# Expert weights on another queue, and a finer cut of the last sum, in an embedding, attention and mixture-of-experts tower

## The chip, the cores and the metric

The kernel runs on one core of one Trainium2 chip. The metric is device time in microseconds (us) from launch to end. The kernel before was timed in three runs.

## The reference

Sixteen sequences of 128 tokens (2048 tokens, width 128, float32) pass through three layers:

```python
h = tok_ref(x, ...)                          # token + position + masked row/column embedding, layer norm
h = h + attn_ref(layernorm(h), ...)          # 8 heads of 16, softmax, projection, residual, layer norm
h = h + ffn_ref(layernorm(h), ...)           # the experts
# ffn_ref, on xt of shape (2048, 128): 8 groups of 8 experts
c1 = top-2 of xt @ g1, softmax over the two          # group weights
c2 = top-2 inside each group, softmax over the two   # expert weights
hid = relu(xt @ W1[g, e] + b1[g, e])                 # 128 -> 256
y   = hid @ W2[g, e] + b2[g, e]                      # 256 -> 128
out = sum over g, e of c1[g] * c2[g, e] * y
```

Only 2 groups x 2 experts = 4 experts have a weight other than zero for a token, so the kernel computes 4 x 2048 rows, sorted by expert, not 64 x 2048.

## The kernel before

**Stages.** The five engines run programs of their own and meet at semaphores. Embedding and loading of weights come first, then attention batch by batch (16 batches of 128 tokens, in groups of CH = 4), with the router's work woven in. The router gives each token four picks, and GpSimd (POOL) scatters a copy of the token's row for each pick into a DRAM tensor `dispatched_rows`, which has a region for each expert (`dispatch`, L497 to L504; 64 indirect DMAs).

**The expert loop.** A table, made on VectorE (L1450 to L1477), lists tiles of 128 rows of one expert each, in expert order. There are NT = 128 entries, a part of which is padding. For each tile n the engines do this:
- SyncE (SP) loads the tile's 128 rows into slot n mod 16 of `x_t` (`rows_in`, L359 to L363). From tile 16 on it first waits until the output of tile n - 16 is stored.
- TensorE (PE) transposes it (`tile_in`, L764), multiplies by W1 (`tile_up`, L768) and by W2 (`tile_down`, L776). It runs ahead by stages: the transposition of tile n + 2 and the first product of tile n + 1 stand in its program before the second product of tile n (`tiles`, L796 to L802).
- ScalarE (ACT) copies the tile's W1 and bias out of `experts` into a ring of four (`w1_copy`, L1029) and applies one half of the relu. VectorE (DVE) does the other half, copies the transposed rows, and scales the output by the pick's weight (`outputs`, L1495 to L1500).
- POOL scatters the 128 output rows to `expert_outputs` in DRAM with one indirect DMA (L527), in tile order. Padding rows are out of bounds and are left out.

The first 16 tiles stand apart (`tiles(0, False)`); the rest is a hardware loop of 16 tiles per turn. Between them PE (L825) and ACT (L1066) wait for `experts_late`.

**Late weights.** `experts` holds W1, b1 and W2 of all 64 experts in SBUF. The last LATE = 9 experts share their place with `payload`, the rows that the dispatch DMAs read, so their weights are loaded only when the dispatch is over: four DMAs (`weights_in`, L313 to L318, called at L1025) on ACT's own DMA queue, of 128, 128, 1024 and 1024 KB.

**Row loads and padding on SP.** Before the loop SP writes 16 pads (128 zero rows behind the rows of one expert each) to `dispatched_rows`; ACT writes 8 more. SP then waits for the dispatch and goes through PADS = 8 groups of 8 tiles (L375 to L388). In groups 0 to 4 each row load is followed by the pad of a later expert; each group begins with two register loads. After these come the groups without pads and a loop for the remaining tiles.

**The end.** When all outputs are stored (L394), SP reads them back in four DMAs of four batches each (L396), 1 MB apiece, into `y_in`, which lies over `experts`. DVE has meanwhile added the b2 term (`biases`, L1480). It then adds the four picks of a token one after the other to `h`, 128x512 per instruction, each waiting for the one before (L1526 to L1536). ACT stores each piece as it is summed (L1074 to L1078), in four DMAs of 256 KB.

Of the kernel before, what the change touches and what calls it, by code (L numbers as in the profile page):

```python
# [37 lines left out]
def tower_kernel(nc, x, token_table, pos_table, row_table, col_table, w_spatial, tok_gamma, tok_beta,  # L38
                 W_q, W_k, W_v, W_o, attn_gamma, attn_beta, g1, g2, W1, b1, W2, b2, out):
    B, T = x.shape  # L40
# [10 lines left out]
    G = g1.shape[1]  # L51
    E = g2.shape[2]
    NE = G * E
# [3 lines left out]
    P = 128  # L57
    N = B * T
# [15 lines left out]
    PADS = NE // PR  # L74
    LATE = 9
    assert T == P and D == P and FC == 2

# [3 lines left out]
    with ExitStack() as ctx:  # L81
# [119 lines left out]

        y_in = experts[:].rearrange("p e w -> p (e w)")[:, 0:N * PICKS].rearrange("p (c n) -> p c n", c=NCH)

# [120 lines left out]
        def _(sp):  # L324
# [50 lines left out]
            for k in range(PADS):  # L375
                lo = k * PR % RING
                if k == 2:
                    sp.wait_ge(s("padded_third"), 16 * PR)
                if 2 <= k < PADS - 1:

                    sp.wait_ge(s(f"padded{k % 2}"), 16 * PR * (k // 2))
                sp.load(row_regs[lo:lo + PR], tab_r[0:1, k * PR:(k + 1) * PR])
                if k + 3 < PADS:
                    sp.load(pad_regs, pad_at[0:1, (k + 3) * PR:(k + 4) * PR])
                for r in range(PR):
                    rows_in(k * PR // RING, lo + r)
                    if k + 3 < PADS:
                        pad(r, f"padded{k % 2}")  # L388
            with sp.Fori(NE // RING, NT // RING) as it:
                sp.load(row_regs, tab_r[0:1, bass.ds(it * RING, RING)])  # L390
                for r in range(RING):
                    rows_in(it, r)

            for r in range(RING):  # L394
                sp.wait_ge(s(f"y_stored{r}"), 16 * (NT // RING))
            for c in range(NCH):  # L396
                sp.dma_start(y_in[:, c, :].rearrange("p (q n) -> p q n", q=CH),
                             y_rows[c * CH * P * PICKS:(c + 1) * CH * P * PICKS, :].rearrange(
                                 "(q p j) d -> p q (j d)", j=PICKS, q=CH)).then_inc(s(f"y_in{c}"), 16)


        @block.gpsimd
        def _(pool):
# [18 lines left out]
            for k in range(3):  # L422
                pool.wait_ge(s("third_set"), 6)
                nc.gpsimd.memset(same_third[32 * k:32 * k + 32, 32 * k:32 * k + 32], 1.0
                                 ).then_inc(s("seq_consts"), 1)
            pool.wait_ge(s("seq_consts"), 3)
            for k in range(3):
                nc.gpsimd.affine_select(out=pick_seq[:], in_=pick_seq[:], compare_op=ALU.not_equal, fill=1.0,
                                        base=-32 * k, pattern=[[-1, B]], channel_multiplier=1
                                        ).then_inc(s("pick_set"), 1)  # L430
                pool.wait_ge(s("pick_set"), k + 1)
            nc.gpsimd.memset(rc_T[:], 0.0).then_inc(s("rc_zero"), 1)

            pool.wait_ge(s("max_set"), 1)
            for i in range(HQ):
                for g in range(HB):
# [29 lines left out]
                             ).then_inc(s("v_zero"), 1)  # L466
            nc.gpsimd.memset(neg_max[:], 0.0).then_inc(s("neg_zero"), 1)

# [65 lines left out]
        def _(pe):  # L534
# [12 lines left out]

            pe.wait_ge(s("seq_consts"), 3)
            for c in range(NCH):
# [286 lines left out]
        def _(act):  # L836
# [186 lines left out]
            for k in range(2):  # L1023
                act.wait_ge(s(f"dispatched{k}"), 16 * PICKS * sum(ROUTED[k::2]))
            for g in range((NE - LATE) // E, G):  # L1025
                weights_in(act, g, max(0, NE - LATE - g * E), E, "experts_late")
            nc.scalar.copy(experts[:, NE - LATE:NE, FF:FF + FC], b1_late[:]).then_inc(s("b1_late_here"), 1)
# [45 lines left out]

            for c in range(NCH):  # L1074
                act.wait_ge(s("summed"), c + 1)
                act.dma_start(out[c * CH:(c + 1) * CH].rearrange("q p d -> p q d"), h[:, c * CH:(c + 1) * CH, :]
                              ).then_inc(s("stored"), 16)
            act.wait_ge(s("stored"), 16 * NCH)  # L1078


        @block.vector
        def _(dve):
# [74 lines left out]
            for k, most in ((1, MAX_H - 1), (2, MAX_W - 1)):  # L1157
                part = slice(32 * k, 32 * k + 32)
                tk.then(V.scalar_tensor_tensor(codes[part, :], fl[k][part, :], float(most), fl[4][part, :], ALU.min,
                                               ALU.add))  # L1160
            dve.wait_ge(s("pick_set"), 3)
            for c in range(NCH):
# [96 lines left out]
            def maxima(b, half):  # L1259
                if b == 0:  # L1260
                    dve.wait_ge(s("neg_zero"), 1)
                dve.wait_ge(s("scores"), b + 1)
                V.tensor_reduce(neg_max[:, b % 2, 64 * half:64 * half + 64].rearrange("p (i u) -> p i u", u=32)[:, :, 0:HB],  # L1263
                                scores[:, 2 * half:2 * half + 2, 0:256].rearrange("p i (g t) -> p i g t", g=HB),
                                AX_X, ALU.max, negate=True).then_inc(s("neg_max"), 1)
# [258 lines left out]
            for c in range(NCH):  # L1524
                biases(c)
            for c in range(NCH):  # L1526
                dve.wait_ge(s("bias_added"), NCH)
                dve.wait_ge(s(f"y_in{c}"), 16)
                fin.start()
                picks = y_in[:, c, :].rearrange("p (q j d) -> p q j d", q=CH, j=PICKS)  # L1530
                hc = h[:, c * CH:(c + 1) * CH, :]
                for j in range(PICKS):
# [31 lines left out]
```

## Time and profile before

| | |
|---|---|
| three runs | 417.94 us median, 416.78 to 419.03 |
| the profiled execution's own time | 418.39 us |
| its span | 416.6 us |
| mean granted TensorE clock | 0.822 of full speed |
| busy: PE, DVE, POOL, ACT | 278.7, 263.4, 219.7, 163.7 us |

The span is 1.8 us shorter than the execution's own time. The page cuts the span into 40 slices of 10.4 us; digits are tenths of a slice in which the engine was busy, PEclk is the granted clock in tenths, and DMA is the mean busy share of the 16 DMA engines.

```profile
PE   2363877877887785032003999898998989897800
DVE  3999663465966967637001777687876767674137
ACT  2002344674583562230002556455654645452100
POOL 7211000010077478677780677777777777777700
PEclk9995599988988958555555999999999999998655
DMA  2699950000011011010759665553333333221077
```

Slices 1 to 5 are the embedding and the loading of weights, up to slice 19 follow attention and routing, slices 20 to 22 the dispatch and its end, 23 to 38 the expert loop, and the last two the read-back, the sum and the store.

### The profile page before, as it was taken

The page shows a single profiled execution, that of the slowest core. Times are in us where ns is not written, and L with a number is a line of the kernel's source. Part 1 is how long each engine was busy: PE and PEld are TensorE (multiplying, and loading weights), DVE is VectorE, ACT ScalarE, POOL GpSimd, SP SyncE. Part 2 cuts the span into 40 slices and gives each one's busy share as a digit, 9 for nine tenths or more (in the row PEclk, how much of TensorE's full clock was granted, in tenths as well). Part 3 has the DMA queues.
Part 4 walks back from the last instruction along what each step waited for, and adds up shares of the span by engine and source line. Part 5 has one row for each costly group of instructions (what it writes and reads, how often), then busy time and mean ns, then how long its engine had stood idle before and what let it go on. Part 6 is the DMA issues. An engine that isn't in the chain of part 4 may idle for free.

```text
span 416.6 us, 9247 instructions
## 1 busy us (share of the span) xinstructions
PE 278.7 (67%) x2414; PEld 230.6 (55%) x2415; DVE 263.4 (63%) x897; ACT 163.7 (39%) x457; POOL 219.7 (53%) x271
## 2 busy tenths in 40 slices
PE   2363877877887785032003999898998989897800
PEld 1151545655655553021003989798987979886600
DVE  3999663465966967637001777687876767674137
ACT  2002344674583562230002556455654645452100
POOL 7211000010077478677780677777777777777700
PEclk9995599988988958555555999999999999998655
DMA  2699950000011011010759665553333333221077
GB/s 51 201 350 349 352 174 1 2 2 2 2 54 52 2 54 53 26 52 32 160 114 312 132 140 129 121 130 92 85 87 88 91 84 90 66 51 21 0 270 234
DMA packets 57976, 44.85 MB, mean 108 GB/s; under 512 B 9101, under 2 KB 53737, under 8 KB 57945
## 3 DMA queue, kind: packets, MB, share of 16 engines
q1 hardware_dynamic: 46168, 31.97, 28.4%
q0 software_dynamic: 6144, 8.56, 7.0%
q10 hardware_dynamic: 5632, 3.95, 3.2%
q8 instruction: 14, 0.23, 0.2%
q14 instruction: 18, 0.14, 0.1%
HBM read 30.46 MB, written 18.16 MB: 117 GB/s over the span
## 4 chain that ended last, share of the span: by engine, by line
PE 32%; DVE 23%; issue 13%; SPq 11%; DMA 8%; POOL 7%; ACT 5%; POOLq 0%; ACTq 0%; DVEq 0%
PE scores L773 4%; DVE stage_area L1263 4%; SPq L363 4%; PE routed L783 4%; POOL dispatched_rows L502 3%; PE context L783 3%; SPq L357 3%; POOL expert_outputs L527 3%; DMA stage_area<-dispatched_rows 3%; DMA expert_outputs<-stage_area 3%; DVE h L1533 2%; PE scores L766 2%; PE scores L618 2%; PE turned L773 2%; PE projected L773 2%
## 5 line engine op out<-in xcount | busy, mean ns | idle before, releaser
L527 POOL DMA_INDIRECT expert_outputs<-stage_area x128 | 125.9, 983 | 51.1 <-issue 26.9
L502 POOL DMA_INDIRECT dispatched_rows<-experts,pick_row x64 | 62.7, 980 | 49.9 <-DVE experts L1408 31.6
L1043 ACT ACTIVATE stage_area<-scores,stage_area 128x128 f32<-128x128 f32 x128 | 47.0, 367 | 70.5 <-PE scores L773 69.0
L766 PE MATMUL scores<-ident,stage_area 128*128 128x128 f32 x128 | 37.8, 295 | 37.1 <-DMA stage_area<-dispatched_rows 30.8
L1488 DVE COPY stage_area<-scores 128x128 f32<-128x128 f32 x128 | 36.1, 282 | 35.7 <-PE scores L766 35.4
L773 PE MATMUL scores<-stage_area 128*128 128x128 f32 x256 | 54.5, 295 | 0.0
L1036 ACT COPY stage_area<-experts 128x258 f32 x128 | 50.8, 398 | 8.4 <-DVE stage_area L1492 7.1
L766 PEld LDWEIGHTS scores<-ident,stage_area 128*128 128x128 f32 x128 | 18.6, 145 | 43.6 <-issue 31.1
L773 PEld LDWEIGHTS scores<-stage_area 128*128 128x128 f32 x256 | 41.3, 201 | 1.1
L783 PE MATMUL routed<-experts,stage_area 128*128 x256 | 40.2, 281 | 0.3 <-ACT stage_area L1043 0.2
L783 PE MATMUL context<-experts,stage_area 128*128 x256 | 40.0, 280 | 0.0
L474 POOL TENSOR_TENSOR h<-h,bet_a 128x512 f32<-128x512 f32 x4 | 5.4, 1344 | 58.1 <-ACT stage_area L902 58.1
L783 PEld LDWEIGHTS routed<-experts,stage_area 128*128 128x128 f32 x256 | 34.5, 195 | 0.9 <-issue 0.9
L783 PEld LDWEIGHTS context<-experts,stage_area 128*128 128x128 f32 x256 | 34.5, 196 | 0.2 <-issue 0.2
L1263 DVE TENSOR_REDUCE stage_area<-scores 128x4 f32<-128x512 f32 x32 | 20.6, 684 | 21.7 <-PE scores L618 21.6
L1499 DVE TENSOR_SCALAR stage_area<-routed,stage_area 128x128 f32<-128x128 f32 x64 | 22.4, 351 | 11.7 <-PE routed L783 10.0
L1499 DVE TENSOR_SCALAR stage_area<-context,stage_area 128x128 f32<-128x128 f32 x64 | 22.5, 351 | 11.2 <-PE context L783 10.1
L1492 DVE TENSOR_SCALAR stage_area<-turned,stage_area 128x128 f32<-128x128 f32 x64 | 22.4, 350 | 7.3 <-PE turned L773 6.5
L773 PE MATMUL turned<-stage_area 128*128 128x128 f32 x128 | 26.3, 287 | 0.0
L773 PE MATMUL projected<-stage_area 128*128 128x128 f32 x128 | 26.3, 288 | 0.0
L1492 DVE TENSOR_SCALAR stage_area<-projected,stage_area 128x128 f32<-128x128 f32 x64 | 22.4, 350 | 4.4 <-PE projected L773 3.5
L882 ACT ACTIVATE stage_area<-scores 128x512 f32<-128x512 f32 x32 | 17.3, 590 | 10.7 <-PE scores L633 10.7
(225 smaller groups left out, 527.5 us busy)
## 6 DMA issues: line engine op xcount, KB each, us to landing
experts<-in_L_ffn_W_dram SPq DMA_DIRECT2D x12, 1024.0 KB, 11.8
stage_area<-dispatched_rows SPq DMA_DIRECT2D x128, 66.0 KB, 2.0
experts<-expert_outputs SPq DMA_DIRECT2D x4, 1024.0 KB, 9.1
dispatched_rows<-pad_rows SPq DMA_DIRECT2D x57, 66.0 KB, 3.8
experts<-in_L_ffn_W_dram ACTq DMA_DIRECT2D x2, 1024.0 KB, 8.3
expert_outputs<-stage_area POOLq DMA_INDIRECT x128, 2.2
experts<-in_L_ffn_W_dram SPq DMA_DIRECT2D x2, 896.0 KB, 12.0
dispatched_rows<-experts,pick_row POOLq DMA_INDIRECT x64, 2.3
```

The source lines that it names most:

```text
L502: nc.gpsimd.indirect_dma_start(x_rows, bass.IndirectOffsetOnAxis(ap=pick_row[:, c % 2, q, j:j + 1], axis=0), payload[:, c % 2, q, j, :], N ...
L527: nc.gpsimd.indirect_dma_start(y_rows, bass.IndirectOffsetOnAxis(ap=x_t[:, r, D:D + 1].bitcast(U32), axis=0), y_t[:, r, :], None, bounds_c ...
L766: nc.tensor.transpose(x_bank[r % 2][:, 0:128], x_t[:, r, 0:D], ident[:]).then_inc(s("xT_t_ps"), 1)
L773: nc.tensor.matmul(h_bank[k][r % 2][:, 0:128], w1[:, k, :], xT_t[:, r % 2, :], start=True, stop=True).then_inc(s(f"h_ps{k}"), 1)
L783: ins = nc.tensor.matmul(y_bank[r % 2][:, 0:128], hT_t[:, r % 2, k, :], w2[:, k, :], start=(k == 0), stop=(k == FC - 1))
L882: nc.scalar.activation(probsT[:, b % 2, 2 * half:2 * half + 2, :, :].rearrange("p i g t -> p i (g t)"), scores[:, 2 * half:2 * half + 2, 2 ...
L1036: nc.scalar.copy(w_now[:, r % W_BUFS, :], experts[:, bass.ds(e, 1), 0:FF + FC].squeeze(1)).then_inc(s("w1_now"), 1)
L1043: nc.scalar.activation(hT_t[:, r % 2, 0, :], h_bank[0][r % 2][:, 0:128], ACT.Relu, bias=w_now[:, r % W_BUFS, FF:FF + 1]).then_inc(s("hT0"), 1)
L1263: V.tensor_reduce(neg_max[:, b % 2, 64 * half:64 * half + 64].rearrange("p (i u) -> p i u", u=32)[:, :, 0:HB], scores[:, 2 * half:2 * half ...
L1488: V.tensor_copy(xT_t[:, r % 2, :], x_bank[r % 2][:, 0:128]).then_inc(s("xT_t"), 1)
L1492: V.tensor_scalar(hT_t[:, r % 2, 1, :], h_bank[1][r % 2][:, 0:128], w_now[:, r % W_BUFS, FF + 1:FF + 2], 0.0, ALU.add, ALU.max).then_inc(s ...
L1499: V.tensor_scalar(y_t[:, r, :], y_bank[r % 2][:, 0:128], x_t[:, r, D + 1:D + 2], None, ALU.mult).then_inc(s(f"y_tile{r % 2}"), 1)
```

## The change

1. The four DMAs of the late weights leave ACT's program and are issued by SP, on SP's DMA queue, after row load and pad 15, ahead of the register loads for tile 16. What waits for them is as before.
2. The read-back, the sum and the store at the end go in six pieces of 4, 4, 4, 2, 1 and 1 batches, where there were four of 4. The same bytes are read, added and stored. DVE's wait for the b2 terms stands once ahead of the loop.
3. Three semaphores of the set-up (`seq_consts`, `pick_set`, `neg_zero`) are merged into others (`third_set`, `v_zero`) with counts that mark the same points, which gives the two new pieces of the read-back semaphores of their own.

```diff
+    SUMMED = ((0, 4), (4, 8), (8, 12), (12, 14), (14, 15), (15, 16))
...
-        y_in = experts[:].rearrange("p e w -> p (e w)")[:, 0:N * PICKS].rearrange("p (c n) -> p c n", c=NCH)
+        y_in = experts[:].rearrange("p e w -> p (e w)")[:, 0:N * PICKS].rearrange("p (b n) -> p b n", b=B)
...
                     rows_in(k * PR // RING, lo + r)
                     if k + 3 < PADS:
                         pad(r, f"padded{k % 2}")
+                if k == 1:
+                    for g in range((NE - LATE) // E, G):
+                        weights_in(sp, g, max(0, NE - LATE - g * E), E, "experts_late")
...
-            for c in range(NCH):
-                sp.dma_start(y_in[:, c, :].rearrange("p (q n) -> p q n", q=CH),
-                             y_rows[c * CH * P * PICKS:(c + 1) * CH * P * PICKS, :].rearrange(
-                                 "(q p j) d -> p q (j d)", j=PICKS, q=CH)).then_inc(s(f"y_in{c}"), 16)
+            for c, (lo, hi) in enumerate(SUMMED):
+                sp.dma_start(y_in[:, lo:hi, :], y_rows[lo * P * PICKS:hi * P * PICKS, :].rearrange(
+                    "(q p j) d -> p q (j d)", j=PICKS, q=hi - lo)).then_inc(s(f"y_in{c}"), 16)
...
-            for g in range((NE - LATE) // E, G):
-                weights_in(act, g, max(0, NE - LATE - g * E), E, "experts_late")
             nc.scalar.copy(experts[:, NE - LATE:NE, FF:FF + FC], b1_late[:]).then_inc(s("b1_late_here"), 1)
...
-            for c in range(NCH):
+            for c, (lo, hi) in enumerate(SUMMED):
                 act.wait_ge(s("summed"), c + 1)
-                act.dma_start(out[c * CH:(c + 1) * CH].rearrange("q p d -> p q d"), h[:, c * CH:(c + 1) * CH, :]
-                              ).then_inc(s("stored"), 16)
-            act.wait_ge(s("stored"), 16 * NCH)
+                act.dma_start(out[lo:hi].rearrange("q p d -> p q d"), h[:, lo:hi, :]).then_inc(s("stored"), 16)
+            act.wait_ge(s("stored"), 16 * len(SUMMED))
...
-            for c in range(NCH):
-                dve.wait_ge(s("bias_added"), NCH)
+            dve.wait_ge(s("bias_added"), NCH)
+            for c, (lo, hi) in enumerate(SUMMED):
                 dve.wait_ge(s(f"y_in{c}"), 16)
                 fin.start()
-                picks = y_in[:, c, :].rearrange("p (q j d) -> p q j d", q=CH, j=PICKS)
-                hc = h[:, c * CH:(c + 1) * CH, :]
+                picks = y_in[:, lo:hi, :].rearrange("p q (j d) -> p q j d", j=PICKS)
+                hc = h[:, lo:hi, :]
                 for j in range(PICKS):
                     ins = V.tensor_tensor(hc, hc, picks[:, :, j, :], ALU.add)
                     if j < PICKS - 1:
```

## Rows read from the trace of the kernel before

**Rows 1.** The page's costliest group: busy, mean ns of one | idle before, releaser.

```profile
L527 POOL DMA_INDIRECT expert_outputs<-stage_area x128 | 125.9, 983 | 51.1 <-issue 26.9
```

**Rows 2.** Timeline of POOL: start, duration, instruction [idle before <-releaser]. Tiles 0, 1, 127.

```profile
230.43 1.01 POOL L527 DMA_INDIRECT expert_outputs<-stage_area  x1 [11.75 <-DVE stage_area L1499]
232.32 0.99 POOL L527 DMA_INDIRECT expert_outputs<-stage_area  x1 [0.89 <-DVE stage_area L1499]
...
394.63 0.98 POOL L527 DMA_INDIRECT expert_outputs<-stage_area  x1 [0.30 <-issue]
```

**Rows 3.** Timeline of all engines, loop start: late weights, row loads, transpositions, outputs.

```profile
216.84 0.36 ACTq L315 DMA_DIRECT2D experts<-in_L_ffn_W_dram  x1
...
218.09 0.37 SPq L363 DMA_DIRECT2D stage_area<-dispatched_rows  x1
218.20 0.60 ACTq L317 DMA_DIRECT2D experts<-in_L_ffn_W_dram  x1
...
220.44 0.35 SPq L363 DMA_DIRECT2D stage_area<-dispatched_rows  x1
...
227.04 0.45 PE L766 MATMUL scores<-ident,stage_area 128*128 128x128 f32 x1 [0.15 <-issue]
...
229.26 0.35 DVE L1499 TENSOR_SCALAR stage_area<-routed,stage_area 128x128 f32<-128x128 f32 x1 [0.50 <-PE routed L783]
```

**Rows 4.** Issue to landing: all 128 row loads (L363); late W2 loads (L317, ACTq).

```profile
DMA to landing us min/median/max: 1.8/2.0/6.3
...
DMA to landing us min/median/max: 2.2/6.2/10.2
```

**Rows 5.** SP's queue at the kernel's start: a 1 MB weight; pad of 66 KB (L351).

```profile
41.42 2.86 SPq L317 DMA_DIRECT2D experts<-in_L_ffn_W_dram  x1
...
DMA to landing us min/median/max: 9.4/9.4/9.4
```

**Rows 6.** Chain: SP at pad 15 and row 16. Timelines: row 34, tile 34.

```profile
236.23 0.33 SPq L357
...
238.13 0.35 SPq L363
...
262.79 0.36 SPq L363 DMA_DIRECT2D stage_area<-dispatched_rows  x1
...
266.29 0.32 PE L766 MATMUL scores<-ident,stage_area 128*128 128x128 f32 x1 [1.24 <-DMA stage_area<-dispatched_rows]
```

**Rows 7.** Timeline of PE: transpositions of tiles 4, 16 and 18.

```profile
230.93 0.38 PE L766 MATMUL scores<-ident,stage_area 128*128 128x128 f32 x1
...
243.39 0.27 PE L766 MATMUL scores<-ident,stage_area 128*128 128x128 f32 x1
...
246.53 0.32 PE L766 MATMUL scores<-ident,stage_area 128*128 128x128 f32 x1 [0.64 <-issue]
```

**Rows 8.** Stretches (last numbers: granted clock, DMA share, GB/s), and PE between them.

```profile
230.00:240.00 10.00, 10.00 (x85) 10.00 (x84) 8.06 (x27) 6.16 (x19) 6.92 (x7) 0.94 0.61 137
...
377.59 0.33 PE L766 MATMUL scores<-ident,stage_area 128*128 128x128 f32 x1 [1.89 <-DMA stage_area<-dispatched_rows]
...
380.00:381.00 1.00, 1.00 (x6) 1.00 (x6) 0.55 (x3) 0.37 (x1) 0.70 (x2) 0.50 0.02 1
```

**Rows 9.** The end: read-backs and sum in the timeline; landings of the read-backs (L397).

```profile
396.81 2.40 SPq L397 DMA_DIRECT2D experts<-expert_outputs  x4
402.66 11.21 DVE L1533 TENSOR_TENSOR h<-h,experts 128x512 f32<-128x512 f32 x16 [5.19 <-DMA experts<-expert_outputs]
...
DMA to landing us min/median/max: 5.8/9.1/12.5
```

**Rows 10.** Groups of VectorE by form: additions and products on 256 and 128 columns.

```profile
L1378 DVE TENSOR_TENSOR wide<-one_hot,routed 128x256 f32<-128x256 bf16 x8 | 3.0, 415 | 2.2 <-PE routed L700 2.2
...
L1391 DVE TENSOR_TENSOR wide<-pair_vals,one_hot 128x128 f32<-128x128 f32 x8 | 2.1, 304 | 0.1
```

**Rows 11.** Issue to landing of the last store (L1076), issued at 413.9.

```profile
DMA to landing us min/median/max: 2.3/2.3/2.3
```

More of the change, by code:

```diff
@@ L424, in _ @@
                 nc.gpsimd.memset(same_third[32 * k:32 * k + 32, 32 * k:32 * k + 32], 1.0
-                                 ).then_inc(s("seq_consts"), 1)
-            pool.wait_ge(s("seq_consts"), 3)
+                                 ).then_inc(s("third_set"), 1)
+            pool.wait_ge(s("third_set"), 9)
             for k in range(3):
@@ L429, in _ @@
                                         base=-32 * k, pattern=[[-1, B]], channel_multiplier=1
-                                        ).then_inc(s("pick_set"), 1)
-                pool.wait_ge(s("pick_set"), k + 1)
+                                        ).then_inc(s("third_set"), 1)
+                pool.wait_ge(s("third_set"), 10 + k)
             nc.gpsimd.memset(rc_T[:], 0.0).then_inc(s("rc_zero"), 1)
@@ L466, in _ @@
                              ).then_inc(s("v_zero"), 1)
-            nc.gpsimd.memset(neg_max[:], 0.0).then_inc(s("neg_zero"), 1)
+            nc.gpsimd.memset(neg_max[:], 0.0).then_inc(s("v_zero"), 1)
             comb = Steps(pool, "combine_steps")
@@ L546, in _ @@
                              ).then_inc(s("table_proj"), 1)
-            pe.wait_ge(s("seq_consts"), 3)
+            pe.wait_ge(s("third_set"), 9)
             for c in range(NCH):
@@ L1160, in _ @@
                                                ALU.add))
-            dve.wait_ge(s("pick_set"), 3)
+            dve.wait_ge(s("third_set"), 12)
             for c in range(NCH):
@@ L1260, in maxima @@
                 if b == 0:
-                    dve.wait_ge(s("neg_zero"), 1)
+                    dve.wait_ge(s("v_zero"), 3)
                 dve.wait_ge(s("scores"), b + 1)
```

## The prediction, made before the changed kernel ran

> **What bounds the kernel now.** I read the page's costliest groups first, then POOL's timeline through the expert loop, then all engines at its two ends. The costliest group is POOL's scatter [rows 1]: 128 of them, 0.98 us each, and the idle time before them is to a large part "issue", time in which POOL waits for nobody. Its timeline says the same more sharply [rows 2]: from tile 1 at 232.32 to tile 127 at 394.63 there are 126 steps in 162.31 us, 1.288 us each, which is 0.98 busy and 0.30 issue. No step between them is longer. So the loop is POOL's, from the second scatter to the last, and the kernel ends when POOL began plus 128 steps, plus the tail. Everything else in the loop (PE at about 1.04 us a tile once its clock is up, the row loads) counts only where it starves POOL.
>
> The loop's start is set by data [rows 3]. SP issues row 0 at 218.09, just as ACT has put 2.25 MB of late weights on its own queue (216.84 to 218.80). The reader is to see the gap between row 2's issue at 220.44 and its transposition at 227.04. A row load lands in 2.0 us in the median, but up to 6.3 here, beside the weights, whose last DMA needs 10.2 [rows 4]. After that the path is fixed: transposition of tile 2, output of tile 0 on DVE 2.22 later, scatter 1.17 after that.
>
> The tail begins when the last scatter has landed: SP's four read-backs, then DVE [rows 9].
>
> **The change, part by part.** The semaphore merges and the single b2 wait keep the same points in the same programs; I cost them at nothing.
>
> *Start of the loop.* The weights leave the DMA engines free from 218 on. Row 2 then lands at 220.44 + 2.0 = 222.45, and tile 2 is transposed about 4.55 us earlier than at 227.04. ACT gets its 1.96 us of issue back too, so its copies of W1 are there in time. First scatter 230.43 - 4.5 = 225.9, second 227.8, then 1.288 each: tile 13 at 243.3, and POOL is ready for tile 14 at 244.55. If the pads alone slow the rows (landing up to 6.3), this gain shrinks towards nothing; at 1.8 us it is 4.7.
>
> *The same weights later.* SP ends pad 15 at 236.56 [rows 6]. The four issues, 1.96 us as on ACT [rows 3], follow, and row 16, which went out at 238.13, goes out at 240.1. SP has 2.25 MB in front of it in the same queue. What that means is seen at the kernel's start [rows 5]: with 1 MB weights ahead of it, SP can issue one only every 2.9 us, and a pad of 66 KB that stood behind such weights landed 9.4 us after its issue, where 66 KB alone need about 2. So row 16 lands when the weights have passed. They begin to flow some 1.5 us after the first issue at 236.6 (below the 1.8 that a whole row needs, [rows 4]), take 2.25 x 2.9 = 6.5 us, some 0.8 more because POOL's scatters and pad 15 share the engines, and row 16 itself some 0.5: the estimate is 246.0. Its bounds: 244.7 if nothing shares; 248.1 if the last weight needs the 10.2 us of before from its issue at 237.9.
>
> Who waits for row 16? PE transposes tile 16 ahead of the second product of tile 14, in program order, so tiles 14 and 15 are held with it. PE would have come there at about 239 and idles 6 to 7 us. After an idle time of only 1.89 us the granted clock was at 0.5 (1.2 GHz of 2.4) a little later, with PE busy again [rows 8]; at that level a tile takes (230.93 - 227.04) / 2 = 1.94 us, against (243.39 - 230.93) / 12 = 1.04 at full clock [rows 3, 7]. At the loop's start the half clock lasted until 231.2 (0.94 over the stretch from 230 to 240 is 1.2 us at half), 4.2 us after tile 2. I take that here too. Tile 14: 246.0 + 2.2 + 1.2 = 249.4 on POOL, where before it stood at 232.32 + 13 x 1.288 = 249.06. Tile 16 needs tile 18's transposition, at 246.0 + 2 x 1.94 + 0.9 for the entry into the hardware loop (1.07 in the trace: 246.53 against 243.39 + 2 x 1.04), which is 250.8. From there to the scatter 2.6 us, since the clock is coming up (3.4 at half clock, by the first tile, with the DVE-to-POOL part of 1.17 fixed): 253.4, against 232.32 + 15 x 1.288 = 251.64. After that POOL is the slower one again. The loop ends 1.8 us later than before. With the bounds for row 16 this is +0.5 to +3.9. The 4.5 us of the start are lost in POOL's wait ahead of tile 14.
>
> SP's own lateness of 2.0 us stays as well. Row 34 went out at 262.79 and its tile was transposed at 266.29 [rows 6]; 2.0 later and with 2.6 to the scatter of tile 32 that is 270.9. POOL was at tile 32 at 232.32 + 31 x 1.288 = 272.25, and will be at 274.0. So this is covered now, but only by 1.35 us against the old schedule.
>
> *The tail.* DVE's sixteen additions of 128x512 run without a break: 11.21 us for 16, each piece of four 2.79 [rows 9]. The read-backs land at 402.6 and then every 2.7 us, the last at 398.3 + 12.5 = 410.8, just ahead of DVE's need at 411.0. Landing and adding are thus level, and the first piece, which starts DVE, is as large as before. The last four batches took DVE 2.86 us. Cut in 2, 1, 1 they are 12 instructions instead of 4: four of 256 columns at 0.415 + 0.02 and eight of 128 at 0.30 + 0.02 [rows 10], less 0.08 where no wait lies between pieces: 1.66 + 1.2 + 1.26 = 4.1 us, 1.25 more. The last store has 64 KB in place of 256. The 256 KB needed 2.3 us [rows 11], 66 KB row loads 1.8 to 2.0 [rows 4]: I take 1.9, a gain of 0.4 (0 to 0.5). The tail is 0.85 us longer, within +0.5 to +1.4.
>
> **Sum.** 418.39 + 1.8 + 0.85 = 421.0 for this execution. It was 0.45 above the median of the runs, so the forecast is 420.6 against 417.94, slower by 0.6%.
>
> **Rivals.**
>
> *The rows are not held.* Only the issue moves: row 16 goes out at 240.1 and lands in 2 to 2.5 us, and the weights come in beside it. Then POOL keeps its early start until SP's later rows catch it, at tile 32: 270.9 in place of 272.25, a gain of 1.35. With the tail this gives 417.94 - 1.35 + 0.85 = 417.4, not slower. It speaks for it that on two queues rows and weights did flow side by side [rows 4]; against it is the pad behind the weights [rows 5]. It decides by the time of tile 16's transposition: at half clock the loop comes out even if that stands at 244.3, at full clock if at 246. The Trainium skill, "DMA: Bandwidth & Descriptors", section "Issuing engines are not separate DMA queues", has a rule that would lead here: DMAs from different engines run on the same 16 engines and interleave, so that the choice of the issuing engine saves only its time to issue. The same page, "Queues, rings and completion order", has each ring consumed in order, and turns between the rings of SP and ACT; by that the move to SP's queue is what puts rows behind weights. The pad at 9.4 us agrees with the second, and I give the first the smaller chance.
>
> *The queue fills.* SP's issue of a 1 MB weight took 2.86 us where the queue was full [rows 5]. If rows, pads and weights together fill it, or the weights need the full 10.2 us, tile 16 comes at 248.1, the loop ends 3.9 later, and the time is 417.94 + 3.9 + 0.85 = 422.7. Against it: only 2.25 MB stand there, and the first two 1 MB weights were not held.
>
> *The finer tail pays.* If DVE really follows the landings, it ends one small piece after the last one: 410.8 + 1.3 = 412.1, where it was 413.87, and with the shorter store this is 2.2 less in place of 0.85 more. With the loop at +1.8 the time is 417.5. Against it: the 11.21 us for 16 additions leave no room for a wait.
>
> **How the numbers follow.** Forecast 0.55, rows not held 0.20, queue full 0.13, tail pays 0.12. A measurement of this kernel tells about 0.5% (2.1 us) from no change; the limits are 415.85 and 420.03. Slower gets most of the forecast's share and all of the full queue's, less what lies under 420.03: 0.53. Same gets the rest of the forecast and most of the two rivals at 417.4 and 417.5: 0.38. Faster needs two of the gains at once, 0.09. The range, 417.2 to 422.9, reaches from the two lower rivals to the full queue.
>
> **What would show it.** Start: tile 2 transposed near 222.5, first scatter near 226. Hold: SP's weights at 236.6, tile 16's transposition near 246 with a PE idle time of 6 to 7 us before it, POOL idle some 5 us before tile 14, granted clock 0.5 for some 4 us after. Loop: last scatter near 396.4. Tail: DVE busy 12.5 us without a break, in 24 additions; last store landing in 1.9. I am wrong if row 16 lands before the weights, if the clock stays up, or if DVE waits between pieces.

## The result and the profile after

The changed kernel is slower by 1.2%: 422.95 us in the median of 4 runs (420.76 to 424.17) against 417.76 (416.78 to 419.03), ratio 1.0117 with a 95% interval of 1.0065 to 1.0169. The direction and the main wait were forecast; the forecast size, 2.7 us (420.6 against 417.94), was about half of the 5.2 that came.

First, SP and POOL at the start of the loop, from the timeline of the changed kernel (start, duration, instruction, idle time before it; the columns of [rows 2]). SP's row loads are L364 here, its weights L316 and L318, POOL's scatters L530.

```profile
218.23 0.37 SPq L364 DMA_DIRECT2D stage_area<-dispatched_rows  x1
...
226.36 1.01 POOL L530 DMA_INDIRECT expert_outputs<-stage_area  x1 [7.55 <-DVE stage_area L1499]
...
236.32 1.25 SPq L316 DMA_DIRECT2D experts<-in_L_ffn_W_dram  x1
237.63 0.43 SPq L318 DMA_DIRECT2D experts<-in_L_ffn_W_dram  x1
238.11 0.43 SPq L316 DMA_DIRECT2D experts<-in_L_ffn_W_dram  x1
238.58 0.58 SPq L318 DMA_DIRECT2D experts<-in_L_ffn_W_dram  x1
241.03 0.36 SPq L364 DMA_DIRECT2D stage_area<-dispatched_rows  x1
...
252.46 0.98 POOL L530 DMA_INDIRECT expert_outputs<-stage_area  x1 [7.70 <-DVE stage_area L1499]
...
256.31 0.98 POOL L530 DMA_INDIRECT expert_outputs<-stage_area  x1 [0.95 <-DVE stage_area L1499]
...
399.34 0.98 POOL L530 DMA_INDIRECT expert_outputs<-stage_area  x1 [0.30 <-issue]
```

The loop starts 8.1 us after SP's first row load, where it took 12.3 before (230.43 - 218.09, [rows 2, 3]). Then, ahead of tile 14, POOL stands still for 7.70 us. This is the only long gap between tile 1 and tile 127; before, there was none. The chain of waits names the cause, and the timeline of PE shows what came after it.

```profile
241.03 8.04 DMA stage_area<-dispatched_rows
```

```profile
249.11 0.47 PE L769 MATMUL scores<-ident,stage_area 128*128 128x128 f32 x1 [9.08 <-DMA stage_area<-dispatched_rows]
251.09 0.42 PE L769 MATMUL scores<-ident,stage_area 128*128 128x128 f32 x1
253.01 0.42 PE L769 MATMUL scores<-ident,stage_area 128*128 128x128 f32 x1
254.93 0.32 PE L769 MATMUL scores<-ident,stage_area 128*128 128x128 f32 x1
256.00 0.27 PE L769 MATMUL scores<-ident,stage_area 128*128 128x128 f32 x1
```

Row 16 needed 8.04 us from issue to landing, against 2.0 in the median of before [rows 4]. PE waited 9.08 us for it, and then ran three tiles at 1.94 us each, (254.93 - 249.11) / 3, before it was back at 1.07. Stretches of PE and of the DMA engines (columns of [rows 8]) show the clock fall during the idle time:

```profile
238.00:240.00 2.00, 1.96 (x16) 1.62 (x14) 1.63 (x6) 0.94 (x3) 1.39 (x3) 1.00 0.67 180
...
242.00:244.00 2.00, 0.00 (x0) 0.00 (x0) 0.00 (x0) 0.00 (x0) 1.39 (x3) 1.00 1.01 341
244.00:246.00 2.00, 0.00 (x0) 0.00 (x0) 0.00 (x0) 0.00 (x0) 0.76 (x1) 0.69 1.07 351
246.00:248.00 2.00, 0.00 (x0) 0.00 (x0) 0.00 (x0) 0.00 (x0) 0.00 (x0) 0.50 1.10 349
...
254.00:256.00 2.00, 2.00 (x15) 2.00 (x14) 1.15 (x4) 1.04 (x4) 0.98 (x1) 0.75 0.67 136
```

PE's column, the first after the length of the stretch, is empty while the DMA engines are full (1.0 and more) at 341 to 351 GB/s. The granted clock falls from 1.0 (2.4 GHz) to 0.5 (1.2 GHz) at about 244.8 (0.69 over the stretch from 244 to 246), when PE has been idle since 240.0, and comes back at about 255.0 (0.75 from 254 to 256), when PE has been at work again since 249.1.

Last, the end of the changed kernel, which answers to [rows 9, 11]: read-backs, VectorE's additions, and the landing of the last store (L1077).

```profile
401.52 4.03 SPq L401 DMA_DIRECT2D experts<-expert_outputs  x6
407.25 12.50 DVE L1533 TENSOR_TENSOR h<-h,experts 128x512 f32<-128x512 f32 x24 [5.33 <-DMA experts<-expert_outputs]
...
DMA to landing us min/median/max: 1.6/1.6/1.6
```

VectorE is busy 12.50 us without a break in place of 11.21 (the line names the form of the first of its 24 additions). The last store lands in 1.6 us in place of 2.3.

**Where the time went.** From SP's first row load to the last scatter it was 394.63 - 218.09 = 176.5 us, now 399.34 - 218.23 = 181.1, which is 4.6 more. From the first read-back to the end of the span it was 416.6 - 396.8 = 19.8, now 421.8 - 401.5 = 20.3, 0.5 more. Ahead of the loop 0.1 is added. Together this is the 5.2 us by which the two spans differ (421.8 - 416.6).

Executions of one kernel differ by several us before the loop begins (SP's first row load stands between 215.7 and 227.8 in the traces below), so I compare traces by the first of these two lengths, "the loop length", and use ratios of runs beside it. The traces of e3, e4, e8 and e12 below were taken in slow executions (over 1.5% above the fastest of the same kernel; e12's took 432.69 us), which the ratios leave out, so there the ratio is the stronger evidence.

### The profile page after: what moved, and what is told of

The parts are those of the page before. It is cut to its first block, busy times and chain, and to the rows that moved or that the text cites. A ratio compares the mean times of both kernels' runs of the same rounds, so it can differ in the third digit from the quotient of the medians.

```text
span 421.8 us, 9256 instructions
## 1 busy us (share of the span) xinstructions
PE 279.7 (66%) x2414; PEld 232.5 (55%) x2415; DVE 263.4 (62%) x905; ACT 163.3 (39%) x457; POOL 219.9 (52%) x271
## 4 chain that ended last, share of the span: by engine, by line
PE 41%; DVE 22%; issue 10%; DMA 9%; SPq 6%; POOL 5%; ACT 5%; POOLq 1%; DVEq 0%; ACTq 0%
PE scores L776 6%; PE routed L786 5%; PE context L786 5%; DMA stage_area<-dispatched_rows 4%; POOL dispatched_rows L505 3%; DVE stage_area L1263 3%; PE scores L769 3%; DVE h L1533 3%; PE turned L776 3%; DMA expert_outputs<-stage_area 3%; PE projected L776 3%; PE projected L597 2%; PE scores L621 2%; PE scores L633 2%; SPq L364 2%
## 5 line engine op out<-in xcount | busy, mean ns | idle before, releaser
L530 POOL DMA_INDIRECT expert_outputs<-stage_area x128 | 125.9, 984 | 55.6 <-DVE stage_area L1499 28.4
L769 PEld LDWEIGHTS scores<-ident,stage_area 128*128 128x128 f32 x128 | 18.7, 146 | 46.5 <-issue 27.3
L776 PE MATMUL turned<-stage_area 128*128 128x128 f32 x128 | 26.6, 290 | 0.0
## 6 DMA issues: line engine op xcount, KB each, us to landing
experts<-in_L_ffn_W_dram SPq DMA_DIRECT2D x14, 1024.0 KB, 11.8
```

The source lines that it names most:

```text
L530: nc.gpsimd.indirect_dma_start(y_rows, bass.IndirectOffsetOnAxis(ap=x_t[:, r, D:D + 1].bitcast(U32), axis=0), y_t[:, r, :], None, bounds_c ...
L769: nc.tensor.transpose(x_bank[r % 2][:, 0:128], x_t[:, r, 0:D], ident[:]).then_inc(s("xT_t_ps"), 1)
L776: nc.tensor.matmul(h_bank[k][r % 2][:, 0:128], w1[:, k, :], xT_t[:, r % 2, :], start=True, stop=True).then_inc(s(f"h_ps{k}"), 1)
```

## The experiments

| kernel | ratio (95% interval) | loop length | tile 16 transposed after the first row load | POOL idle, tiles 14 to 20 |
|---|---|---|---|---|
| before | 1 | 176.5 | 25.3 | none |
| changed | 1.0117 (1.0065 to 1.0169) | 181.1 | 30.9 | 7.70 |
| e1, weights alone | 1.0089 (1.0055 to 1.0122) | 182.3 | 32.8 | 9.47 |
| e12, the same again | 1.0081 (1.0044 to 1.0118) | 181.3 | 31.6 | 8.57 |
| e2, six pieces alone | 0.9996 (0.9951 to 1.0041) | 176.2 | | none |
| e3, ACT's queue, same moment | 1.0061 (1.0029 to 1.0093) | 179.8 | 27.3 | 3.12, 1.35, 3.75 |
| e4, SP's queue, late wait | 1.0067 (1.0032 to 1.0101) | 181.2 | 31.7 | 8.57 |
| e5, ACT's queue at tile 16, late wait | 1.0012 (0.9971 to 1.0053) | 177.0 | 23.3 | 3.77 at tile 18 |
| e6, ACT's queue at tile 42, late wait | 1.0166 (1.0131 to 1.0201) | 179.4 | | none; 4.48 at tile 48 |
| e7, pieces 2, 4, 4, 4, 2 | 1.0008 (0.9966 to 1.0050) | 176.3 | | none |
| e9, ACT's queue, 128 KB per tile | 0.9896 (0.9842 to 0.9950) | 173.5 | | none over 0.5 |
| e10, SP's queue, two lumps | 1.0121 (1.0059 to 1.0182) | 178.7 | 26.6 | 3.22 |
| e11, e9 with e7 | 0.9898 (0.9829 to 0.9966) | 173.5 | | 0.99 at tile 16 |

(Lengths and idle times in us. e8, e6 with the end of e7, is told with them. POOL's 0.3 us of issue and the gaps of 0.9 at half clock are left out of the last column.)

**The two halves of the change.** e1 has the end of before:

```diff
-    SUMMED = ((0, 4), (4, 8), (8, 12), (12, 14), (14, 15), (15, 16))
+    SUMMED = ((0, 4), (4, 8), (8, 12), (12, 16))
```

> The late weights alone go to SP's queue; the end of the kernel is as before, in four pieces of four batches. Theory H (hold): row load 16 stands behind 2.25 MB in SP's own queue, lands near 249, PE idles about 9 us ahead of tile 16's transposition, POOL about 7.7 us ahead of tile 14's scatter. Of these 4.1 us are paid by the earlier start, so the last scatter is 4.7 us later than before and the time is 417.8 + 4.7 = 422.5, ratio 1.011. Rival T (the tail): if the finer pieces at the end were what made the changed kernel slow, this one is at most 2 us slower than before, ratio under 1.005.

e2 has the six pieces, and the weights where they were before, on ACT's queue ahead of the loop.

> Only the end is changed: six pieces of 4, 4, 4, 2, 1 and 1 batches; the weights are on ACT's queue as before. Theory D (VectorE sets the end): 24 additions without a break take 12.5 us in place of 11.2, the last store lands 0.7 us sooner after its issue, so the time is 0.5 us above before, 418.3, ratio 1.001. Rival L (the landings set the end): VectorE ends one small piece after the last landing, and the time is 2.2 us below before, ratio 0.995.

e1 gives nearly the whole loss: ratio 1.0089, loop length 182.3 (the two kernels' intervals overlap, so the difference from 1.0117 says nothing). PE and POOL in its timelines:

```profile
250.86 0.48 PE L769 MATMUL scores<-ident,stage_area 128*128 128x128 f32 x1 [10.62 <-DMA stage_area<-dispatched_rows]
...
254.20 0.98 POOL L530 DMA_INDIRECT expert_outputs<-stage_area  x1 [9.47 <-DVE stage_area L1499]
```

e2 cannot be told from before by its runs (0.9996, 0.9951 to 1.0041). Its timeline has VectorE's whole 12.50 us, and the stretch from the first read-back to the end is 418.0 - 397.7 = 20.3 us, the same 0.5 us more as in the changed kernel. Theory D stands for this cut. Rival L, a gain of 2.2 us, is out, and so is rival T of e1.

```profile
397.67 3.74 SPq L398 DMA_DIRECT2D experts<-expert_outputs  x6
403.46 12.50 DVE L1532 TENSOR_TENSOR h<-h,experts 128x512 f32<-128x512 f32 x24 [4.64 <-DMA experts<-expert_outputs]
```

**Which gate holds PE.** Two things stand ahead of PE at tiles 16 to 18: row 16 (for the transposition that runs two tiles ahead), and the wait for `experts_late` between tile 15's second product and tile 18's transposition. e4 takes away the second, e3 the first.

e4, on top of e1; the same in ACT's program:

```diff
-            pe.wait_ge(s("experts_late"), ...)
-            with pe.Fori(1, NT // RING - 1) as it:
-                tiles(it, False)
+            with pe.Fori(1, 3) as it:
+                tiles(it, False)
+            pe.wait_ge(s("experts_late"), ...)
+            with pe.Fori(3, NT // RING - 1) as it:
+                tiles(it, False)
```

> As the first kernel of this set (weights on SP behind row 15, end as before), but PE and ACT wait for the late weights only ahead of tiles 48 on, not of tile 16 (tile n never belongs to an expert above n, and the late ones are 55 to 63). Theory H: no change against the first kernel, since the row load is what holds PE: 422.5, ratio 1.011. Rival W (the wait for the weights holds PE, the row only beside it): the hold goes away and the time falls to 415 to 418, ratio under 1.002.

```profile
254.15 0.47 PE L769 MATMUL scores<-ident,stage_area 128*128 128x128 f32 x1 [7.84 <-DMA stage_area<-dispatched_rows]
...
257.49 0.98 POOL L530 DMA_INDIRECT expert_outputs<-stage_area  x1 [8.57 <-DVE stage_area L1503]
```

The hold is all there (31.7 us to tile 16, loop length 181.2, ratio 1.0067 where W needed less than 1.002), so on SP's queue it is the row, and the wait behind it adds nothing that shows. Theory H stands, W falls.

e3 has the weights in ACT's program of the first 16 tiles, and the wait where it was:

```diff
                 for r in range(RING):
+                    if isinstance(it, int) and it == 0 and r == 12:
+                        for g in range((NE - LATE) // E, G):
+                            weights_in(act, g, max(0, NE - LATE - g * E), E, "experts_late")
                     relu(it, r)
```

> The four weight DMAs are issued at about the same moment as in the changed kernel (near 237), but by ACT, ahead of its relu of tile 12, on ACT's queue. The wait for them stays ahead of tile 18's transposition, and the end is as before. Theory H (queue order): row 16 is no longer behind them, goes out near 236.5 to 238 and lands within 2 to 6.3 us, so that tile 16 is transposed by about 244 and POOL has tile 14 in time or nearly; PE is then held at tile 18 by the wait for the weights until about 248. The loop ends between 1 us earlier and 0.5 us later than before, time 416.8 to 418.3, ratio 0.998 to 1.001. Rival C (contention: the DMA engines are full from 240 to 248 whichever queue is used): row 16 lands at 247 or later all the same, time 421 or more, ratio over 1.007.

```profile
249.58 0.33 PE L766 MATMUL scores<-ident,stage_area 128*128 128x128 f32 x1 [3.11 <-DMA stage_area<-dispatched_rows]
...
255.59 0.47 PE L766 MATMUL scores<-ident,stage_area 128*128 128x128 f32 x1 [2.42 <-issue]
```

SP's issue of row 16 in its timeline, and the step of its chain of waits ahead of 255.59:

```profile
243.52 0.36 SPq L364 DMA_DIRECT2D stage_area<-dispatched_rows  x1
...
243.40 10.65 DMA experts<-in_L_ffn_W_dram
```

Here the first row load stands at 222.32 and the weights go out at 241.00, 18.7 us after it (18.1 in the changed kernel). Tile 16 is transposed at 27.3 us in place of 30.9: with the weights out of SP's queue the row comes 3.6 us sooner. Of these, 1.6 us are issue: the row goes out 21.2 us after SP's first and not 22.8, since SP has no weights to issue. Its landing, from 243.52 to about 249.5, is still 6 us, 2.0 less than the 8.04 behind the weights and 4 more than the median of before. So the order in SP's queue is one part of the hold, and weights that flow beside the row on any queue are another. Then tile 18 is held until 255.59 with no row late. PE's line says "issue" (PE waits for nothing that the profile shows), the wait for `experts_late` stands at this place, and the chain names the last weights, which landed at 243.40 + 10.65 = 254.05. POOL's idle times are 3.12, 1.35 and 3.75 us, 8.2 together. I had expected 416.8 to 418.3 us and a ratio of at most 1.001. It was 1.0061. So theory H named one cost, and there were three: queue order, the wait itself, and row loads slowed beside the weights.

**Both gates away, one lump.** e5 joins e4's late wait with ACT's queue; ACT issues the four DMAs between its tiles 15 and 16.

> Both gates are taken away at once: ACT issues the late weights on its own queue between its tiles 15 and 16, and PE and ACT wait for them only ahead of tile 48. End as before. Theory G (two gates in series, row 16 behind the weights in SP's queue and the wait for the weights at tile 16; either alone costs 8 to 9 us of POOL's time): the hold is gone, POOL idles at most 2 us near tiles 14 to 20 because rows land in up to 6 us beside the weights. The loop keeps 2 to 3.4 us of the 4.1 us earlier start (SP's row issue binds near tile 32), time 414.5 to 416 against 417.8, ratio 0.992 to 0.996. Rival C (the DMA engines cannot feed rows and 2.25 MB at this point, whichever queue and wait): POOL still idles 5 us or more, ratio 1.000 or above.

```profile
241.71 6.82 DMA stage_area<-dispatched_rows
...
248.57 0.33 PE L766 MATMUL scores<-ident,stage_area 128*128 128x128 f32 x1 [3.12 <-DMA stage_area<-dispatched_rows]
...
251.64 0.98 POOL L527 DMA_INDIRECT expert_outputs<-stage_area  x1 [3.77 <-DVE stage_area L1502]
```

The long hold is gone, but tile 20's row needs 6.82 us to land, PE waits 3.12 us for it, and POOL idles 3.77 us at tile 18, 0.73 at tile 16 and 0.94 at tile 19 (0.3 of each is issue). That eats the earlier start, 4.3 us: loop length 177.0, ratio 1.0012. Rival C's result came, though its 5 us did not quite.

**Later still.** e6 is the same with ACT's issue ahead of tile 42; e8 adds the end of e7.

> As the kernel before this one, but ACT issues the weights ahead of its relu of tile 42, when the pads are over and row loads have slack. Theory G: no hold anywhere, the loop keeps 3.4 us (4.1 of earlier start, less what SP's row issue with pads takes back near tile 32); time 414.4, ratio 0.992. Rival S (SP's pace of 1.34 us a tile with pads takes all of it back): last scatter as before, ratio 0.999 to 1.001. Rival C: POOL idles near tile 48, ratio 1.000 or above.

```profile
278.45 11.74 DMA experts<-in_L_ffn_W_dram
...
291.71 0.47 PE L766 MATMUL scores<-ident,stage_area 128*128 128x128 f32 x1 [5.80 <-issue]
...
295.15 0.98 POOL L527 DMA_INDIRECT expert_outputs<-stage_area  x1 [4.48 <-DVE stage_area L1504]
298.37 0.99 POOL L527 DMA_INDIRECT expert_outputs<-stage_area  x1 [2.23 <-DVE stage_area L1504]
```

A miss. ACT issued at 277.1 to 279.05. PE came to the wait ahead of tile 50's transposition at 285.9 (291.71 - 5.80) and stood there until 291.7; POOL idled 4.48 and 2.23 us. No long hold was left at tile 16, and at tile 32 POOL idled 1.38 us (0.3 of it issue), where SP's pace with pads was expected to take 0.7. What was wrong is the place: it left the weights 8.8 us from their first issue, and the last of them landed after 13.1 (278.45 + 11.74 = 290.19). The ratio, 1.0166, is larger than the loop length explains (2.9 us, 0.7%). The traced execution's own time, 422.48 us, is 1.1 under the median of its runs, and the rest is not settled.

> The weights as in the kernel with ACT's issue at tile 42, the end as in the kernel with pieces of 2, 4, 4, 4 and 2. Theories G and D together: gains add, 3.4 + 1.1 = 4.5 us, time 413.3, ratio 0.989. If only one of them holds, 0.992 or 0.997; with neither, 1.000.

e8 gave 1.0103 (1.0070 to 1.0137) where 0.989 was expected, with 4.68 us at tile 48 in its trace. It says the same as e6 and nothing more on the end.

**How much of the hold is bytes.** e10 starts from e4 and puts 1 MB, the last W2, behind row and pad 31:

```diff
                 if k == 1:
-                    for g in range((NE - LATE) // E, G):
-                        weights_in(sp, g, max(0, NE - LATE - g * E), E, "experts_late")
+                    weights_in(sp, G - 2, NE - LATE - (G - 2) * E, E, "experts_late")
+                    sp.dma_start(experts[:, (G - 1) * E:NE, 0:FF], W1[G - 1] ...)
+                if k == 3:
+                    sp.dma_start(experts[:, (G - 1) * E:NE, FF + FC:EW], W2[G - 1] ...)
```

> As the kernel with the weights on SP's queue and the late wait, but only 1.25 MB of the 2.25 MB stand behind row load and pad 15; the last 1 MB stands behind row load and pad 31. Theory H (row 16 waits for every byte ahead of it in SP's queue): tile 16 is transposed 1 MB / 0.35 = 2.9 us sooner than in the changed kernel, counted from SP's first row load (30.9 us there, 28.0 here), and POOL idles 4.8 us there instead of 7.7. The second lump holds row 32 for some 3 to 4 us, of which POOL's lead over the rows covers a part. Loop 1.8 us longer than before, or up to 4.7 if the second hold is not covered; ratio 1.004 to 1.011. Rival (the hold is a fixed cost of a queue that holds weights at all): 30.9 us and 7.7 us at the first lump as before.

```profile
240.25 0.35 SPq L364 DMA_DIRECT2D stage_area<-dispatched_rows  x1
...
244.50 0.37 PE L773 MATMUL scores<-ident,stage_area 128*128 128x128 f32 x1 [4.25 <-DMA stage_area<-dispatched_rows]
...
247.77 0.98 POOL L534 DMA_INDIRECT expert_outputs<-stage_area  x1 [3.22 <-DVE stage_area L1507]
```

Tile 16 came at 26.6 us, 4.3 sooner than in the changed kernel (2.9 forecast) and 5.1 sooner than in e4, for 1 MB less. A part of that is issue. The row's own landing took 4.25 us (240.25 to 244.50), where it took 8.04 in the changed kernel and 6.48 in e4: 3.8 and 2.2 us less, with the forecast 2.9 between them. POOL idled 3.22 us at tile 14 (4.8 forecast). The second lump cost it 2.21 at tile 30. The loop length, 178.7, is 2.1 us over before (1.8 forecast), but the runs' ratio, 1.0121, is no smaller than that of one lump. The traced execution's own time, 420.32 us, is 1.8 under the median of its runs, and where the others lost more is not settled: the hold shrank with the bytes, the time did not.

**No lump at all.** e9 has e4's late wait and sends one expert's W1 or W2 (128 KB) behind ACT's relu of each tile from 2 to 19 (`piece` is one `act.dma_start` of 128 KB):

```diff
                     relu(it, r)
+                    if isinstance(it, int) and 0 <= it * RING + r - 2 < 2 * LATE:
+                        piece(it * RING + r - 2)
```

> The late weights go out on ACT's queue as eighteen DMAs of 128 KB, one behind the relu of each tile from 2 to 19, and are waited for ahead of tile 48. End as before. Theory R (rate: what starves POOL is that 2.25 MB come in one lump at full speed of the DMA engines, about 0.35 MB per us, while row loads in this stretch have only 1 to 4 us of slack): at 128 KB per tile of 1.29 us the engines carry weights, rows, pads and outputs together, a row lands in 2 to 4 us, POOL has no idle time over 1 us, and the loop keeps 3 us or more of the 4.1 us earlier start; ratio 0.992. Rival C (debt: the 2.25 MB cost POOL 4 us or more wherever they pass while SP writes pads): POOL's idle times sum up to 4 us again, ratio 0.999 to 1.002.

Its landings of all row loads (as [rows 4]) and POOL's largest idle time after tile 1:

```profile
DMA to landing us min/median/max: 1.7/1.9/3.6
...
267.70 0.98 POOL L527 DMA_INDIRECT expert_outputs<-stage_area  x1 [1.37 <-DVE stage_area L1512]
...
390.01 0.98 POOL L527 DMA_INDIRECT expert_outputs<-stage_area  x1 [0.30 <-issue]
```

The maximum of the row landings is 3.6 us, where it was 6.3. Loop length 173.5, 3.0 us under before; median 413.92 against 417.77, ratio 0.9896. Theory R stands, but for one idle time of POOL over 1 us, at tile 32, and this kernel is 1.0% faster than before. Two things differ from e5: the cut, and that the weights begin at tile 2 and not at tile 16. One lump at tile 2 was not run. Lumps ahead of the loop, at tile 16 and at tile 42 all cost more, so I take the cut for the cause, but it is not shown by itself.

**The end once more.** e7 is the kernel before with other pieces:

```diff
+    SUMMED = ((0, 2), (2, 6), (6, 10), (10, 14), (14, 16))
```

> Only the end is changed, weights as in the kernel before the change: pieces of 2, 4, 4, 4 and 2 batches. Theory D (VectorE runs without a break from the first landing on): the first piece lands about 1.4 us sooner, VectorE starts sooner and has 20 additions in 11.8 us, but cannot end before the last piece has landed and been added (1.75 us after it); so the end comes 0.8 to 1.3 us sooner, ratio 0.997. Rival F (the first landing's time is set by something other than its size): VectorE starts as before, needs 0.6 us more, ratio 1.001.

```profile
400.65 1.80 DVE L1532 TENSOR_TENSOR h<-h,experts 128x256 f32<-128x256 f32 x4 [7.29 <-DMA experts<-expert_outputs]
403.56 2.87 DVE L1532 TENSOR_TENSOR h<-h,experts 128x512 f32<-128x512 f32 x4 [1.10 <-DMA experts<-expert_outputs]
406.59 7.60 DVE L1532 TENSOR_TENSOR h<-h,experts 128x512 f32<-128x512 f32 x12 [0.17 <-DMA experts<-expert_outputs]
```

VectorE starts 3.65 us after the first read-back, where it was 5.85. Of these 2.20 us, 1.27 go in waits for the next pieces (1.10 and 0.17), and 1.06 in dearer additions: 20 take 12.27 us, where 16 took 11.21. So VectorE ends 0.1 later than before, counted from the first read-back. The stretch to the end is 19.5 us against 19.8, with a smaller last store, and the runs show nothing (1.0008). I had expected 0.8 to 1.3 us, with the 20 additions at 11.8 us. The landings of before come every 2.7 us for 1 MB [rows 9] and the additions need 2.8, so a start from a smaller piece buys no lead.

**The best kernel with that end, and e1 again**, on one chip:

> The spread weights together with pieces of 2, 4, 4, 4 and 2 batches at the end. Theory R: no POOL idle time over 1.5 us between tile 1 and the last, loop 173.5 us from SP's first row load to the last scatter, as in the kernel with the spread weights alone (176.5 before). Theory D corrected (landings and VectorE's additions take the same time per piece, so neither a sooner start nor smaller pieces gain more than some tenths): the stretch from the first read-back to the end is 19.5 us, against 19.8 before. Together 3.3 us less than before, ratio 0.992. If the gain of the spread was chance, 0.998 to 1.002.

> The weights alone on SP's queue once more, on the same chip and against the same runs of before as the spread kernel. Theory H: tile 16 transposed 31 to 33 us after SP's first row load, POOL idle 7.7 to 9.5 us ahead of tile 14, loop 181 to 182.5 us, ratio 1.011. If the earlier ratios of this kernel (1.009) owed something to the chip, it lies outside 1.006 to 1.016.

e11: 414.84 against 417.86, ratio 0.9898, loop length 173.5, 19.4 us from the first read-back on. e12: ratio 1.0081, loop length 181.3. The forecasts were 0.992 and 1.011, and both lie within the intervals. Neither the gain of the spread nor the loss of the lump on SP's queue was chance.

## Why the prediction was right, and where it was not

**The start** was right: tile 2 transposed at 222.98 (222.5 forecast), first scatter at 226.36 (225.9). From the first row load to the first scatter it gained 4.2 us (4.5).

**Row 16 behind the weights** was right in the main. e4 shows that on SP's queue the row alone makes the hold, e10 that the hold shrinks with the bytes ahead. But the order in the queue is only a part of it. Of the 6 us by which row 16's landing exceeded the median of 2.0, e3 had 4 with the weights on ACT's queue. The comparison is rough, as the row went out with the last weight there and 1.9 us after it here. The prediction put all of the hold down to the order and priced rows beside the weights at 2 to 2.5 us. The size of the hold was the term that failed: tile 16 at 246.0 was forecast, 27.9 us after the first row load. It was 249.1, or 30.9 (31.6 to 32.8 in e1, e4 and e12), beyond even the upper bound of 248.1. Two parts of it can be read off. Row 16 went out at 241.03 and not at 240.1, because SP's first weight took 1.25 us to issue and not the 0.36 that it took on ACT. And it needed 8.04 us to land and not 5.9. I let 2.25 MB flow from 1.5 us after the first of the four issues; but the two of 1 MB went out only at 238.11 and 238.58, and the engines were not full until about 240 (180 GB/s from 238 to 240, 341 to 351 from 242 to 248). What SP's queue carried (packets, MB, share of the engines) from 242 to 244 and from 246 to 248 in the changed kernel:

```profile
q1 hardware_dynamic: 646, 0.65, 96.4%
...
q1 hardware_dynamic: 1007, 0.60, 96.8%
```

In the first stretch a packet has 1 KB on average. In the second it has 0.6 KB, so smaller packets, of rows and pads, already pass while row 16 has not landed whole. That row 16 waits for the slowest of the 16 engines would fit this, but it was not measured engine by engine.

**The clock** was right in kind: PE idled 9.08 us (6 to 7 forecast), the clock fell, and tiles took 1.94 us (1.94 forecast). From tile 18's transposition to tile 16's scatter it took 3.30 us and not 2.6, since the clock stayed low for 5.9 us from PE's restart and not for the 4.2 that I took (those were counted from tile 2's transposition, when PE had been at work, with gaps, since 223.65); the 0.9 us for the entry into the hardware loop did not appear (251.09 to 253.01 is one plain step). In sum the loop: +1.8 forecast, +3.0 for row 16, +0.7 for the clock, -0.9 for the entry, which is the +4.6 measured.

**The tail** was forecast at +0.85 and measured at +0.5 us, in the changed kernel and in e2. VectorE's share was +1.29 (1.25 forecast). The last store gained 0.7 and not 0.4, and VectorE started 0.1 sooner after the first read-back.

**The rivals.** "The rows are not held" did not happen, and its condition was wrong too: it had rows land in 2 to 2.5 us beside the weights, and they needed 6.8 in e5, 6 in e3 and up to 6.3 before [rows 4]. The Trainium skill ("DMA: Bandwidth & Descriptors", "Issuing engines are not separate DMA queues") has the rule that starting DMAs on several engines saves only the time to issue them. e5 agrees as far as the bytes go: a lump on ACT's queue still made PE wait 3.12 us for a row. It would be misread as "the queue does not matter": at nearly the same moment (e3) the row came 3.6 us sooner from the other queue, 1.6 of it issue. With the late wait, the lump on SP's queue gave a loop length of 181.2 and the one on ACT's 177.0, but that one was issued 4.6 us later in the loop. The Trainium skill ("DMA: Bandwidth & Descriptors", "Queues, rings and completion order") has descriptors consumed in ring order; the rows agree with it, landing 10.9 to 14.5 us after the first weight's issue when behind the weights (the changed kernel, e1, e4, e12) and 8.5 when beside them (e3), a part of which is SP's own issue. "The queue fills" came nearest in size, 422.7. Its condition was in small part what happened: from 242 to 244 SP's queue carried 0.65 MB in 2 us, 3.1 us per MB in place of 2.9, and SP was stopped only for the first weight's 1.25 us. "The finer tail pays" is refuted by e2.

The range (417.2 to 422.9) ended at the measured time: 422.95 is just over its edge, and the ratio applied to the median shown before, 1.0117 x 417.94, is 422.8. So the range held only just, and by the price of the full queue: the loop's own bound was +3.9 us, and +4.6 was measured. That bound was built from one landing beside other traffic, and should have been wider.

## What to carry to other kernels

A bulk transfer that nobody needs soon delays the small loads around it: here one that lands in 2 us alone needed 6 to 7 us beside 2.25 MB on another queue and 6.5 to 9.5 behind them on its own. So count every consumer of the loads issued after it, and how far ahead the program order reaches for them (here two tiles). Taking it off the queue is not enough if its own wait stands too early, or if it passes in one lump while the small loads have little slack: cut into pieces at the loop's own pace and waited for where it is first used, the same 2.25 MB turned a loss of 0.8 to 1.2% into a gain of 1.0%. Finer pieces at the end of a kernel need a price for their own instructions: here landing took 2.7 and adding 2.8 us per MB, and the dearer small additions (1.3 us more for 24, 1.1 for 20) took back what a sooner start or a smaller last store gave.

## What the runs showed that I had not expected

- Row loads on SP's queue slowed to 6 or 7 us though the weights were on ACT's queue (e3, e5); I had put nothing in the sum for it.
- On ACT's queue, four DMAs of 2.25 MB together issued at 277.1 to 279.05 held PE until 291.7, beside SP's row loads and POOL's scatters (e6), while as eighteen DMAs of 128 KB they left no row load over 3.6 us (e9).
- e6 and e10 lost more time in their runs than their traces show, and the cause stays open.
